# A decoder layer on one core: the place of the lone sweep step in a slot, the sum and output jobs, and the layout of TensorE's code

**Profile.** The page is one execution under the profiler, slowest core; times in us unless marked ns, Lnnn a source line. Parts: engine busy times, 40 slices in busy tenths (PEclk is TensorE's granted clock), DMA queues, the critical chain, the costliest instruction groups (busy, mean ns, idle before and its releaser), DMA issues. The chain is left out here.

```text
span 2552.9 us, 44548 instructions
## 1 busy us (share of the span) xinstructions
PE 2153.8 (84%) x16250; PEld 841.2 (33%) x16250; DVE 1743.2 (68%) x3045; ACT 1401.9 (55%) x2578; POOL 1505.7 (59%) x712
## 2 busy tenths in 40 slices
PE   8467888888888888888888888888888888869998
PEld 4222232323222322222223232323232322237776
DVE  6425767676767676767676767676767676548886
ACT  3114565656665656566656565656565655534443
POOL 0204767676767676767676767677777676710000
PEclk9557999999999999999999999999999999989999
DMA  1222222222212121222221212222222120020000
GB/s 53 68 54 81 67 60 70 60 69 59 71 57 71 57 71 58 68 60 71 58 71 58 70 57 68 58 67 62 68 62 69 44 67 21 6 54 18 12 8 13
DMA packets 108558, 142.71 MB, mean 56 GB/s; under 512 B 19049, under 2 KB 84764, under 8 KB 108316
## 3 DMA queue, kind: packets, MB, share of 16 engines
q1 hardware_dynamic: 83878, 75.95, 12.2%
q10 hardware_dynamic: 23158, 59.19, 7.4%
q0 software_dynamic: 1280, 4.20, 0.4%
HBM read 76.69 MB, written 6.29 MB: 33 GB/s over the span
## 5 line engine op out<-in xcount | busy, mean ns | idle before, releaser
L733 POOL TENSOR_TENSOR x_weights<-x_weights,x_gate_T 128x1024 f32<-128x1024 f32 x576 | 1350.5, 2361 | 640.0 <-ACT x_weights L867 639.3
L917 DVE TENSOR_REDUCE x_top<-x_ps_m 128x2 f32<-128x800 f32 (+1 forms) x1024 | 1013.7, 990 | 621.3 <-PE x_ps_m L1079 618.9
L867 ACT ACTIVATE x_weights<-x_ps_s 128x512 f32<-128x512 f32 x1664 | 903.3, 596 | 720.2 <-PE x_ps_s L1095 714.0
L1112 PE MATMUL x_ps_o<-x_weights,x_values 128*32 128x512 f32 x6656 | 928.0, 631 | 24.1 <-ACT x_o_sb L825 21.5
L1079 PE MATMUL x_ps_m<-x_k_aug,x_q_aug 57*128 57x400 bf16 (+1 forms) x2048 | 374.3, 350 | 178.1 <-DVE x_top L917 175.4
L1095 PE MATMUL x_ps_s<-x_q_aug,x_k_aug 60*128 60x256 bf16 x3328 | 336.7, 281 | 87.6 <-issue 73.2
L1095 PEld LDWEIGHTS x_ps_s<-x_q_aug,x_k_aug 60*128 60x128 bf16 x3328 | 112.8, 95 | 689.7 <-issue 344.8
L1050 DVE TENSOR_TENSOR x_weights<-x_weights,x_ps_g 128x1024 f32<-128x1024 f32 x256 | 309.8, 1210 | 18.8 <-ACT x_weights L867 18.8
L1079 PEld LDWEIGHTS x_ps_m<-x_k_aug,x_q_aug 57*128 57x128 bf16 x2048 | 104.5, 96 | 447.6 <-DVE x_top L917 398.2
L1112 PEld LDWEIGHTS x_ps_o<-x_weights,x_values 128*32 128x32 f32 x6656 | 135.2, 110 | 199.7 <-issue 123.0
L1372 POOL DMA_DIRECT2D out_dram<-moe_res x8 | 6.1, 758 | 285.5 <-DVE moe_res L1593 285.5
(11 more groups left out here) (193 smaller groups left out, 1618.4 us busy)
## 6 DMA issues: line engine op xcount, KB each, us to landing
x_k_aug<-x_k_part SPq DMA_DIRECT2D x896, 52.0 KB
x_nat<-in_mask_BxSxS_ik_dram ACTq DMA_DIRECT2D x16, 1601.0 KB, 6.7
x_nat<-in_fside_BxSxS_dram ACTq DMA_DIRECT2D x16, 1601.0 KB, 9.1
x_ctx_nat<-in_ctx_dram SPq DMA_DIRECT2D x16, 768.0 KB
x_q_aug<-x_q_part SPq DMA_DIRECT2D x224, 32.0 KB
x_q_aug<-x_top_part SPq DMA_DIRECT2D x192, 2.0 KB
wav_xin<-in_x_dram SPq DMA_DIRECT2D x8, 256.0 KB, 2.8
x_dram<-wav_x POOLq DMA_DIRECT2D x8, 256.0 KB, 2.5
```

Of the source, the lines that this page charges most:

```text
L733: pool.tensor_tensor(w[:, :, 0:SQ], w[:, :, SQ:], gate_T[:, t, :].unsqueeze(1).to_broadcast([P, HG, SQ]), ALU.mult)\
L867: act.activation(w[:, 2 * e:2 * e + 2, SQ:], ps_s[e][:, :].rearrange("p (h q) -> p h q", h=2), ACT.Exp).then_inc(exp_ready, 1)
L917: dve.tensor_reduce(top4[:, :, :].rearrange("p (e i) h -> p e i h", e=2)[:, :, j * QT + qt, part], ps_m[:, :, 0:PART[part]], AX_X, ALU.max ...
L1112: last = pe.matmul(ps_o[32 * j:32 * j + 32, :], values[u][:, t, (DH + 1) * h:(DH + 1) * h + 32], ring(u, g, t)[:, place, :], start=(t == 0 ...
```

**Starting point.**

- median of 3 runs: 2558.07 us (2557.45 to 2559.91)
- profiled execution, own time: 2554.49 us
- its span: 2552.9 us
- TensorE matmul busy: 2153.8 us (84%), 16250 matmuls
- VectorE busy: 1743.2 us (68%)
- ScalarE busy: 1401.9 us (55%)
- GpSimd busy: 1505.7 us (59%)
- mean granted TensorE clock: 0.927 of full speed

**Task.**

```python
q = _split_heads(query @ wq_k + wq_b, H)
k = _split_heads(key_in @ wk_k + wk_b, H)
v = _split_heads(value @ wv_k + wv_b, H)
logits = jnp.einsum('bhqd,bhkd->bhqk', q, k) / jnp.sqrt(jnp.asarray(dh, q.dtype))
neg = (1.0 - mask.astype(q.dtype)) * -1000000000.0
logits = logits + neg[:, None, :, :]
attn = jax.nn.softmax(logits, axis=-1)
attn = attn * group_prob[:, None, :, :]
out = jnp.einsum('bhqk,bhkd->bhqd', attn, v)
out = out.transpose(0, 2, 1, 3).reshape(query.shape[0], -1, H * dh)
return out @ wo_k + wo_b
```

**Patch.** Five edits. A slot's only sweep step is issued behind the apply on TensorE and behind the gate product on VectorE; of two steps, one stands before and one behind, as before. The sum job goes from slot 5 to slot 6 and is four full transposes in place of four matmuls with picking matrices, and VectorE reads the transposed tile with a stride; the picking matrices are no longer made. The output bias is added to the residual by GpSimd, once a batch, in place of two one-row matmuls. The plain parts of TensorE's code stand one behind the other and end in a branch to the next part's head; all masked parts stand behind them.

```diff
-    jobs = {(g + 1, 5): f"sum{g}" for g in range(3)}
+    jobs = {(g + 1, 6): f"sum{g}" for g in range(3)}
...
-        jobs[0, 5] = "sum3"
+        jobs[0, 6] = "sum3"
...
+            def add_bo(b):
+                pool.wait_ge(x1_loaded, b * 16 + 16)
+                pool.tensor_tensor(x1_nat[:, :, :], x1_nat[:, :, :], bo_sb[:, :].unsqueeze(1).to_broadcast([P, QT, D]), ALU.add)\
+                    .then_inc(x1_biased, 1)
...
+                    if (g, t) == (3, 0):
+                        add_bo(b)
...
             def scale(J, c, g):
-                sums = ps_d[:, 0:QT * HG].rearrange("p (t j) -> p t j", t=QT)
-                kept = ps_d[:, QT * HG:QT * HG * (DH + 1)].rearrange("p (t j d) -> p t j d", t=QT, j=HG)
+                sums = ps_d[:, SQ:].rearrange("p (t j r) -> p t j r", t=QT, j=HG)[:, :, :, DH]
+                kept = ps_d[:, 0:SQ].rearrange("p (t j r) -> p t j r", t=QT, j=HG)[:, :, :, 0:DH]
...
                     steps = sweeps(b, g, u, t, is_last)
-                    for step in steps[0:1]:
+                    for step in steps[:-1]:
                         sweep(*step)
                     if t - 1 in MINE:
...
-                    for step in steps[1:]:
+                    for step in steps[-1:]:
                         sweep(*step)
...
                 elif name[:3] == "sum":
-                    for qt in range(QT):
-                        pe.matmul(ps[:, qt * HG:(qt + 1) * HG], o_sb[:, SQ + qt * P:SQ + (qt + 1) * P], pick[:, :],
-                                  start=True, stop=True)
-                        last = pe.matmul(ps[:, QT * HG + qt * HG * DH:QT * HG + (qt + 1) * HG * DH],
-                                         o_sb[:, qt * P:(qt + 1) * P], keep[:, :, :].rearrange("p j d -> p (j d)"),
-                                         start=True, stop=True)
+                    for k in range(2 * QT):
+                        last = pe.transpose(ps[:, k * P:(k + 1) * P], o_sb[:, k * P:(k + 1) * P], ident[:, :])
...
                     for qt in range(QT):
-                        rows = ps[:, qt * D:(qt + 1) * D]
-                        pe.matmul(rows, ones[0:1, :], bo_row[:, :], start=True, stop=False)
-                        last = pe.matmul(rows, o_T[:, qt * P:(qt + 1) * P], wo_sb[:, :], start=False, stop=True)
+                        last = pe.matmul(ps[:, qt * D:(qt + 1) * D], o_T[:, qt * P:(qt + 1) * P], wo_sb[:, :],
+                                         start=True, stop=True)
...
                     steps = sweeps(b, g, u, t, is_last)
-                    for step in steps[0:1]:
+                    for step in steps[:-1]:
                         sweep(*step, general_way)
...
-                    for step in steps[1:]:
+                    for step in steps[-1:]:
                         sweep(*step, general_way)
 
-            def cycle(b, u, is_first, is_last):
-                for first, end in (((0, 0), C.LATER), (C.LATER, (G, 0))):
-                    over = first == C.LATER and not is_last
+            def plain_part(name, b, u, first, end, is_first, is_last):
+                over = first == C.LATER and not is_last
+                with nc.body(f"x_next_{name}", valid_engines=PE_ONLY):
                     pe.wait_ge(general_made, b + 1 + over)
                     pass_wait(pe, passed)
                     any_mask = pe.to_reg(pe.value_load((either if over else general)[u][0:1, 0:1]))
-                    with pe.If_eq(any_mask, 0):
-                        outline(b, u, first, end, is_first, is_last, False)
-                    with pe.Else():
-                        outline(b, u, first, end, is_first, is_last, True)
+                    pe.br_ne(any_mask, 0, on_true=f"x_masked_{name}", on_false=f"x_plain_{name}")
+                with nc.body(f"x_plain_{name}", valid_engines=PE_ONLY):
+                    outline(b, u, first, end, is_first, is_last, False)
+                    pe.br(f"x_next_{name + 1}")
+
+            def masked_part(name, b, u, first, end, is_first, is_last):
+                with nc.body(f"x_masked_{name}", valid_engines=PE_ONLY):
+                    outline(b, u, first, end, is_first, is_last, True)
+                    pe.br(f"x_next_{name + 1}")
...
+            for part in parts():
+                plain_part(*part)
+            with nc.body(f"x_next_{2 * B}", valid_engines=PE_ONLY):
+                epilogue()
+                pe.br("x_over")
+            for part in parts():
+                masked_part(*part)
```

More of the change, by code:

```diff
@@ L402, in cross_pass @@
     N_PROD = len(PRODUCTS)
+    PE_ONLY = [mybir.EngineType.PE]
     NP = HG // 2
@@ L427, in cross_pass @@
         ones_bf = s.sb("ones_bf", [P, 1], BF16)
-        pick = s.sb("pick", [P, HG])
-        keep = s.sb("keep", [P, HG, DH])
         w_sb = s.sb("w_sb", [P, 2, P])
@@ L435, in cross_pass @@
         bv_sb = s.sb("bv_sb", [P, P])
-        bo_row = s.sb("bo_row", [1, P])
+        bo_sb = s.sb("bo_sb", [P, P])
         nat = s.sb("nat", [P, QT, SK])
@@ L510, in cross_pass @@
         seen_ready, fast_ready, row_ready = s.sem("seen_ready"), s.sem("fast_ready"), s.sem("row_ready")
+        x1_biased = s.sem("x1_biased")
         y2_ready = s.sem("y2_ready")
@@ L567, in _ @@
             wl = [(w_nat[:, 0, :], wq), (w_nat[:, 1, :], wk), (wv_sb[:, :], wv), (bv_sb[:, :], row_bcast(bv)),
-                  (bo_row[:, :], bo.rearrange("(a m) -> a m", a=1)), (b_rows[:, 0, :], bq.rearrange("(a m) -> a m", a=1)),
+                  (bo_sb[:, :], row_bcast(bo)), (b_rows[:, 0, :], bq.rearrange("(a m) -> a m", a=1)),
                   (b_rows[:, 1, :], bk.rearrange("(a m) -> a m", a=1)), (wo_sb[:, :], wo)]
@@ L640, in prologue @@
                 load_ctx(0)
-                sp.wait_ge(made, 8)
+                sp.wait_ge(made, 6)
                 sp.wait_ge(set_dve, N_SET)
@@ L682, in _ @@
             pool.memset(ident[:, :], 0.0).then_inc(zeroed, 1)
-            pool.memset(pick[:, :], 0.0).then_inc(zeroed, 1)
-            pool.memset(keep[:, :, :], 0.0).then_inc(zeroed, 1)
-            pool.wait_ge(zeroed, 3)
+            pool.wait_ge(zeroed, 1)
             pool.affine_select(out=ident[:, :], in_=ident[:, :], compare_op=ALU.not_equal, fill=1.0,
                                base=0, pattern=[[-1, P]], channel_multiplier=1).then_inc(made, 1)
[L688 to L691, removed]
             pool.memset(ones[:, :], 1.0).then_inc(made, 1)
@@ L695, in _ @@
             pool.tensor_copy(ident_bf[:, :], ident[:, :]).then_inc(made, 1)
-            pool.wait_ge(made, 6)
+            pool.wait_ge(made, 4)
             for e in range(2):
@@ L716, in split_k @@
                 pool.tensor_tensor(k_part[2][:, keys], k_f[:, keys], k_part[1][:, keys], ALU.subtract).then_inc(k_split, 1)
+            def add_bo(b):
+                pool.wait_ge(x1_loaded, b * 16 + 16)
+                pool.tensor_tensor(x1_nat[:, :, :], x1_nat[:, :, :], bo_sb[:, :].unsqueeze(1).to_broadcast([P, QT, D]), ALU.add)\
+                    .then_inc(x1_biased, 1)
             def prologue():
-                pool.wait_ge(made, 8)
+                pool.wait_ge(made, 6)
                 rest_q(0, front_prepared)
@@ L980, in residual @@
                 dve.wait_ge(y2_stored, b * 16)
-                dve.wait_ge(x1_loaded, b * 16 + 16)
+                dve.wait_ge(x1_biased, b + 1)
                 dve.tensor_tensor(y2[:, :, :], ps_d[:, 0:QT * D].rearrange("p (t d) -> p t d", t=QT),
@@ L1194, in prologue @@
                 pe.sem_inc(applied, RING)
-                pe.wait_ge(made, 6)
+                pe.wait_ge(made, 4)
                 for name in PREPARE:
@@ L1205, in prologue @@
                     if name == "f0":
-                        pe.wait_ge(made, 8)
+                        pe.wait_ge(made, 6)
                     if name[0] == "f":
@@ L1241, in outline, with parts @@
                         apply(b - 1, G - 1, KT + back, n - LAG, 1 - u)
-                    for step in steps[1:]:
+                    for step in steps[-1:]:
                         sweep(*step, general_way)
-            def cycle(b, u, is_first, is_last):
-                for first, end in (((0, 0), C.LATER), (C.LATER, (G, 0))):
-                    over = first == C.LATER and not is_last
+            def parts():
+                for b in range(B):
+                    for k, (first, end) in enumerate((((0, 0), C.LATER), (C.LATER, (G, 0)))):
+                        yield 2 * b + k, b, b % 2, first, end, b == 0, b == B - 1
+            def plain_part(name, b, u, first, end, is_first, is_last):
+                over = first == C.LATER and not is_last
+                with nc.body(f"x_next_{name}", valid_engines=PE_ONLY):
                     pe.wait_ge(general_made, b + 1 + over)
@@ L1263, in _ @@
             prologue()
-            cycles(cycle)
-            epilogue()
+            pe.br("x_next_0")
+            for part in parts():
[5 more added lines that the diff above has]
+                masked_part(*part)
```

(1 more changed line is left out.)

**Estimate beforehand.** TensorE was taken to set the pace, stalling on VectorE's reduction (175.4 us in all). Savings of 32 (sum job), 9 (output job) and 40 (branches) less 50 (order) gave 31 us less: 2527 us, range 2490 to 2566.

**Outcome.** The edit saved 1.6% of the run time.

The changed kernel takes 2514.48 us (2513.14 to 2521.19) against 2557.76 us before (medians of four runs each): ratio 0.984, 95% interval 0.981 to 0.987, or 43 us less. The span of the profiled execution is 2512.5 us, the mean granted TensorE clock 0.949 of full speed (0.927 before).

The account below looks back on a forecast made before the run.

Parts of the forecast that it names:

- the branches: TensorE's part heads: plain code in one piece drops the jump, register load and compare stay; 40 us saved of 73.2 us waits.
- the new order: Sweep step behind apply and product: slots 4 and 10 wait for product and reduction in a row; 50 us lost over 64 groups.
- the sum job: Four transposes in slot 6, partly hidden by slack behind the exponentials: 0.5 us saved in each of 63 groups, 32 us.
- The output job: Loses two matmuls of four, about 0.66 us, 15 times: 9 us saved.
- slots 10 to 12: Of these the prediction named slot 10: first sweep waits behind slot 9's product and reduction, about 0.7 us lost.
- Slots 4 and 5: Slot 4 about breaks even: its apply starts later and so waits less for the copied sums.
- The strongest way to the other side: Branch wait is the register load, saving only 5 us; slots 4 and 10 lose 90 us: 2602 us; chance of slower 0.18.

**Why the prediction's number held, and which of its steps did not.**

The time, 2514.48 us, lies in the range of 2490 to 2566, and the direction was right. The sum behind it was not: two of its four terms, the branches and the new order, were less than half of what the runs showed, with opposite signs, and their errors of 63 and 65 us cancelled; a third, the sum job, had the right size for a reason that did not hold. That the total came out is luck. **The main cause of the measured outcome is that TensorE no longer jumps over the masked code (103 us less with the layout alone); the new sum and output jobs give 52 us more, and the new order of the sweep step takes 115 us back, which leaves 43 us.** Taken one after the other, the ratios to the kernel before are 0.960 with the new code layout alone, 0.939 with the sum and output jobs too, and 0.984 with the new order as well; the three amounts are worked out from these ratios and add up to 40 us. Part of each is the clock: TensorE spent 178 us of the cross-attention at 1.2 GHz before, 85 us with the layout alone, 3 us with the jobs too, and 34 us in the changed kernel.

- *The branches, 40 us predicted, 103 measured.* The prediction took a little over half of the 73.2 us that the scores waited at the heads of TensorE's code parts, and left the rest to the register load and the compare. In the trace before, 55 of the 73.2 us lie behind the jump and ahead of the load, and 18 us from the load to the scores. With the layout alone the load still took 0.30 us, but TensorE still had work meanwhile, so all 73.2 us went. The prediction also left out the clock: 0.61 us for scores that elsewhere take 0.39, at a granted clock of 0.50 (1.2 GHz). In that case the clock had fallen 0.97 us before TensorE stood, so the stall did not start the slow stretch, though the stretch went on behind it; the two slots behind one of the heads gave 1.1 us a batch. Each of the 32 jumps over a masked part took 3.2 to 4.2 us, partly hidden behind the last matmuls, and with the plain parts in one piece none is recorded between them. The Trainium skill, "Runtime: NRT & Kernel Launch", section "Instruction fetch mechanics", says that instructions are fetched ahead in sequence only, and that a taken branch to a target outside the small window held must first have it fetched. The traces agree in this: the one jump that the new layout keeps, over all masked parts at the end, took 3.77 us, and running on into the next part left no idle time. The Trainium skill, "Advanced Engine Details and Errata", section "Control Flow Timing", gives about 108 ns for a compare-and-branch. The changed kernel's trace agrees: a compare's own record is 0.063 us long, and in one case the next weight load starts 0.11 us after the compare started.
- *The sum and output jobs, 41 us predicted, 52 measured.* The sum job gave about 30 us in slots 5 to 8 (32 predicted), but not by the 0.5 us a group of shorter matmuls that the prediction counted. In groups where the clock stayed full, slots 5 to 8 took as long with the new job as with the old one (for example 8.75 and 8.90 us): what slot 5 gained, slots 6 and 7 gave back. The 30 us came from the clock. With the old job, in the kernel with the new layout alone, it fell to 1.2 GHz in slot 5 in 23 of 56 groups and cost 1.3 to 1.5 us each time; with the new job it fell there in none. The output job gave 18 us (9 predicted): its slot went from 4.24 to 3.02 us. The prediction priced its two one-row bias matmuls by a set of transposes, 0.66 us, which for 15 batches would be 10 us and not 9; in the trace before each took 0.41 us until the next started, as much as the full product beside it.
- *The new order, 50 us lost predicted, 115 measured.* This step failed mostly by what it left out. One place it named was right: slots 10 to 12 lost 57 us (45 predicted), because the gate product of 1.21 us now runs ahead of slot 9's reduction, and slot 10's first sweep waits behind both, 1.30 us in one case. In 9 of the 28 cases of slot 10 in the middle two groups (batches 1 to 14) the slot was 5.7 us or longer, against 4.1 to 4.4 in the others, and in each of the 9 the clock had fallen to its lower level. Slots 4 and 5 lost 11 us (about even predicted), and all other slots but slot 7 gained 8 us. The product's place was tested with the sum job in slot 5: with the order put back on VectorE alone, slot 10 became 2.9 us a batch shorter; but the product then stood ahead of other work that TensorE waits for, and that kernel took 2474.25 us against 2450.56.
- *The wait that no step had.* Slot 7 lost the other 57 us of the new order's 115. The prediction looked at where the sum job's matmuls stand on TensorE, and not at who waits for VectorE to read their result. The job that turns the softmax maxima, in slot 7, shares the PSUM tile, and the scaling by VectorE that frees it now stands behind a reduction whose matmuls come last in slot 6; the job's wait summed to 88.4 us. With the old order it was 34.5 us; with the new order and the sum job back in slot 5 it was no longer among the waits, and the kernel took 2450.56 us, 69 us less by the ratios.
- *The strongest way to the other side, 2602 us,* had the wait at a branch as the register load, so that the new layout would save only 5 us, and the new order losing 90 us in slots 4 and 10. The kernel with the layout alone, 103 us faster, rules the first half out. The 90 us were nearer to the 115 measured than the forecast's own 50, but not by the place: slots 4 and 5 lost only 11 us.

The new order alone on the kernel before cost 94 us without any wait of the top job. There the waits at the old part heads were 101.1 us and not 73.2, since the last work ahead of a jump was a sweep step, which hides 0.25 us of it, and no longer an apply, which hides 1.05 us.

What stays open: why the clock fell in some like cases and not in others, and whether the sum job's four transposes or its later slot kept it up. No run has the four transposes in slot 5 with the old order.

**What to carry to other kernels.**

When both ways of a runtime choice are long, put the usual way in one piece and the rare way elsewhere. Count the clock lost around stalls and not only the stalls, and compare like stretches at the same clock before a gain is put down to shorter work. When work is moved to a later slot, follow its result through every engine that reads it up to the next user of the same buffer: here the matmuls moved well and the scaling behind them landed behind a late reduction. A change of several edits whose total fits the forecast should still be taken apart: the changed kernel with its sweep order put back ran in 2404.87 us, faster than both before (2557.76) and after (2514.48).

**What the runs showed of the hardware that was not expected.**

- A jump over a part's masked code took 3.2 to 4.2 us (32 cases) and left TensorE idle for 2.4 us on average, 3.0 us at most, before the next scores. A jump over the masked code of all parts took 3.77 us, no more than one over a single part. Running on into the next part, with a register load of 0.30 us and a compare, left no idle time in the trace of the kernel with the layout alone.
- In the kernel before the clock fell 0.97 us ahead of a stall, during an apply; at 10 of 31 part heads it had fallen before the stall began.
- Behind waits of 1.3 to 1.5 us the granted clock fell in some cases (9 of 28 in slot 10 of the middle two groups) and not in the others. In the changed kernel, the window with a wait of 1.47 us before slot 10's first sweep, and the one behind it:

```profile
1184.00:1186.30 2.30, 0.76 (x8) 0.31 (x8) 2.05 (x3) 1.08 (x2) 2.27 (x1) 1.00 0.03 6
1186.30:1190.10 3.80, 3.80 (x20) 1.98 (x20) 0.99 (x1) 0.00 (x0) 2.39 (x2) 0.55 0.00 0
```

The second has the clock at 0.55, near the lower level of 1.2 GHz. In it a projection job took 2.04 us and an apply 1.79 us; the same two take 1.16 and 1.07 us at full clock, so the lower clock cost 1.6 us, about as much as the wait itself.
- A matmul with a single row of weights took as long as one with 128 rows: 0.48 and 0.49 us for 128 columns in fp32.
